# Four parity copies of the keys and 32-row score matmuls in six banks, in an eight-core block of attention and experts

## Chip, cores and metric

The kernel runs on all 8 cores of one Trainium2 chip, as one program without communication between the cores: core c takes half (128) of the 256 tokens of batch c // 2. The metric is the device time of the slowest core, in microseconds (us).

## What is computed

Cut to what matters here (`x` is 4 x 256 x 256; 16 experts, 16 heads of width 16):

```python
x = x + L0_xattn(ctx_512, layernorm(x))          # top-76 mask on 256x256 similarities
x = x + L0_ffn(layernorm(x))                     # 16 experts, gate/up 256->512, down 256->256
# L1 cross attention, the stage that the change touches
qh = heads(layernorm(x) @ Wq.T); kh, vh = heads(split(ctx_512 @ Wkv.T))
scores = einsum('bhqd,bhkd->bhqk', qh, kh) / sqrt(16)
attn = softmax(where(causal, scores, -big))
x = x + einsum('bhqk,bhkd->bhqd', attn, vh) @ Wout.T
# L1 ffn: the LAST token's normalised row goes through four dense steps (a vector chain),
# its result is gated per token, then a last layernorm
thought = layernorm(x)[:, -1] @ agg_w + agg_b
for _ in range(4): thought += gelu(layernorm(thought) @ d1_w + d1_b) @ d2_w + d2_b
out = layernorm(x + sigmoid(x @ gate_w + gate_b) * (thought @ bc_w + bc_b))
```

## The kernel before

Every core computes its 128 tokens and, beside them, the last token of its batch (a 129th column), since the vector chain of the last stage starts from it. All synchronisation is by hand: each engine has one program, and counts on semaphores say what it waits for. An engine works strictly in the order in which its program is written.

**First stage and experts.** After the first attention and a norm, a loop over 16 experts runs on all engines. TensorE computes `gate_up(e)` (L428, fp32 16 matmuls, L448; experts 1 to 3 in split fp16, L445) and, three experts later, `down(e-3)` (L451, fp32 8 matmuls, L466), which waits for `h` of that expert. VectorE's loop (L1105 to L1129) does in expert step e, in this order: `gates(e)` (two instructions, L1069), `ups(e)` (a clip, L1075), `products(e-2)` (`h`, L1089, which `down(e-2)` waits for), `scored(e)` (L1081), then what was put there to fill: `keys_in_rows(hd)` (L1097) and `chunk(i)` (L1091), the low half of a piece of the weights of the last stages. ScalarE does the swish, the up bias and the high halves of those chunks.

**Keys.** The keys are `k16`, 256 features (2 tiles of 128 partitions) by 256 keys, in a high and a low fp16 part. A tile holds 8 heads of 16 partitions. A head's scores need only its 16 rows, so the kernel makes for each head a copy `km` of the tile in which every other head's rows are zero, and multiplies the whole tile of queries by it. The 16 high copies are made by VectorE (L1101, steps 6 to 15 of the expert loop), the 16 low ones by GpSimd (POOL) (L961), after `k16`'s and the values' low halves (L952, L954). After them POOL's program has three instructions on the bias rows (L965 to L967), and then waits for the next norm. `km` lies over the weights of experts 0 to 2, which are used up by then.

**Last stages.** What each engine does after the experts is written out as a text in `orders()` (L71). `scores(j)` (L542) does heads 2j and 2j+1 in one PSUM bank: three matmuls over 128 rows and 512 columns (high times high, low keys, low queries, L552) and a fourth that adds the causal mask (L553). It waits for all key copies, and from j = 3 on for the exponentials of the bank's last user, as there are three score banks (L278). VectorE takes the two maxima (L1259, L1260), ScalarE the exponentials (L853), TensorE transposes them (`turn(j)`, L570, four banks, L281), ScalarE and VectorE split them (L862, L1264), and `values(j)` (L580) multiplies by the values. Between these lie the steps of the last token's chain: `last_query` (L668), `last_scores` (L639), `last_values` (L651), `last_column` (L658), `last_project` (L668), `aggregate`, and four times `first` and `second` (L678, L698, L685), with VectorE's `last_x3`, `x3_variance`, `thought` and so on (L1177 to L1223) and POOL's powers (L972). The beginning of TensorE's text is

```python
"own_spread last_query last_scores own_q last_turn last_values scores.0 scores.1 scores.2 last_column scores.3 "
"scores.4 scores.5 last_project scores.6 scores.7 aggregate turn.0 turn.1 turn.2 values.0 turn.3 first.0 values.1 "
```

and VectorE's, which the change leaves as it is,

```python
"... own_q last_values maxima.0 maxima.1 maxima.2 last_column maxima.3 maxima.4 maxima.5 last_x3 maxima.6 maxima.7 "
"x3_variance aggregate turn.0 thought turn.1 variance.0 first.0 turn.2 activations.0 turn.3 gelu_low.0 turn.4 ..."
```

## Time and profile before

| | |
|---|---|
| median of 3 runs | 134.99 us (134.91 to 135.03) |
| the profiled execution's own time | 134.83 us |
| its span on the slowest core (core 6) | 133.0 us |
| spans of the 8 cores | 131.1 to 133.0 us |
| TensorE busy | 85% of the span, 1143 matmuls |
| VectorE busy | 74%, 339 instructions |
| ScalarE busy | 46% |
| POOL busy | 32%, 65 instructions |

The span is from the first to the last instruction of a core; 1.83 us of the profiled execution's time lie around it. Engines in the rows: PE is TensorE (PEld its weight loads), DVE VectorE, ACT ScalarE, POOL GpSimd. Busy matmul time is modelled from starts, and matmuls overlap: their durations add up to more than the time they take, so the distance between starts is the safer number.

### The profile page before, as it was taken

To read this page: it belongs to the slowest core of one execution; us is meant where nothing else is said; L and a number is where in the kernel's file an instruction comes from. 1 tells how busy PE (TensorE), PEld (TensorE's weight loads), DVE (VectorE), ACT (ScalarE), POOL (GpSimd) and SP (SyncE) were. 2 spreads that over 40 slices of the span, in tenths; PEclk is the share of its full clock that TensorE was granted. 3 is DMA by queue.
4 is the path that set the end of the run, shared out by engine and by line. 5 is a ranking of instruction groups with operands and counts; after the bars stand their busy time and mean duration, and the time that the engine had idled before them with its cause. 6 is when DMAs were issued, how large, how long until landed. Compare 5 with 4: busy or idle time off the path is not lost.

```text
span 133.0 us, 3071 instructions; the slowest of 8 cores (131.1 to 133.0 us)
## 1 busy us (share of the span) xinstructions
PE 112.8 (85%) x1143; PEld 88.2 (66%) x1143; DVE 98.3 (74%) x339; ACT 61.1 (46%) x146; POOL 43.1 (32%) x65
## 2 busy tenths in 40 slices
PE   6899999889989996558599998979999699696930
PEld 1466736649889996558599998766445589474610
DVE  0179996447665599999999987365689989779451
ACT  3108798516785643422446665202077983110200
POOL 3104989820001299999600000020000110117101
PEclk9999999999999999999869999995999999555555
DMA  2999999999999995211623200000000000000001
GB/s 69 160 300 286 336 347 298 342 371 316 342 344 341 337 314 150 79 24 59 150 86 94 68 0 0 0 5 0 0 0 5 2 0 5 5 0 5 0 0 39
DMA packets 5072, 17.56 MB, mean 132 GB/s; under 512 B 705, under 2 KB 1025, under 8 KB 5058
## 3 DMA queue, kind: packets, MB, share of 16 engines
q1 hardware_dynamic: 5058, 17.37, 41.9%
q8 instruction: 9, 0.15, 0.4%
q14 instruction: 5, 0.04, 0.1%
HBM read 17.24 MB, written 0.13 MB: 131 GB/s over the span
## 4 chain that ended last, share of the span: by engine, by line
PE 58%; DVE 23%; issue 11%; POOL 3%; ACT 3%; POOLq 1%; DVEq 0%
PE bank L448 12%; PE bank L330 8%; PE bank L466 8%; DVE chain L1094 4%; PE bank L445 3%; DVE g L1069 2%; PE bank L552 2%; DVE mx L1259 2%; DVE slots L1101 2%; DVE h L1089 2%; PE bank L678 2%; PE bank L570 2%; PE bank L361 2%; PE bank L374 2%; PE bank L377 1%
## 5 line engine op out<-in xcount | busy, mean ns | idle before, releaser
L448 PE MATMUL bank<-xn,slots 128*128 128x129 f32 x208 | 27.0, 285 | 0.0
L448 PEld LDWEIGHTS bank<-xn,slots 128*128 128x128 f32 x208 | 25.7, 201 | 0.0
L466 PE MATMUL bank<-h,slots 128*128 128x129 f32 x104 | 14.3, 284 | 6.4 <-DVE h L1089 6.4
L466 PEld LDWEIGHTS bank<-h,slots 128*128 128x128 f32 x104 | 12.6, 193 | 7.3 <-DVE h L1089 7.3
L789 ACT ACTIVATE t<-g 128x258 f32<-128x258 f32 x16 | 6.7, 417 | 19.9 <-DVE g L1069 19.9
L330 PE MATMUL bank<-ones 128*128 128x512 f16 x41 | 14.0, 485 | 1.5 <-POOL mhalf L891 1.2
L1069 DVE TENSOR_SCALAR g<-bank,gb 128x129 f32<-128x129 f32 x32 | 9.7, 344 | 4.6 <-PE bank L448 3.2
L1094 DVE SCALAR_TENSOR_TENSOR chain<-stage,chain 128x512 f16<-128x512 f32 x13 | 11.4, 892 | 0.7 <-ACT chain L817 0.7
L972 POOL TENSOR_TENSOR crstd<-cvar,mhalf 128x1 f32<-128x1 f32 x5 | 2.7, 548 | 28.0 <-DVE cvar L1196 28.0
L961 POOL TENSOR_TENSOR slots<-k,pack 128x256 f16<-128x256 f16 x16 | 11.5, 756 | 0.0
L780 ACT ACTIVATE u<-bank,ub 128x129 f32<-128x129 f32 x32 | 9.8, 358 | 0.9 <-PE bank L448 0.8
L908 POOL TENSOR_TENSOR slots<-slots 128x1536 f16<-128x1536 f32 x3 | 9.3, 3104 | 0.3 <-ACT slots L730 0.3
L330 PEld LDWEIGHTS bank<-ones 128*128 128x128 f16 x41 | 4.7, 122 | 6.9 <-issue 3.3
L1081 DVE TENSOR_TENSOR u<-u,scB 128x258 f32<-128x258 f32 x16 | 8.8, 558 | 0.6 <-ACT scB L810 0.6
L942 POOL TENSOR_TENSOR rstd<-vare,mhalf 128x2 f32<-128x2 f32 x2 | 1.4, 708 | 23.1 <-DVE vare L1029 23.1
L853 ACT ACTIVATE slots<-bank,nb 128x256 f32<-128x256 f32 x16 | 6.7, 473 | 4.5 <-DVE nb L1260 4.4
L1089 DVE TENSOR_TENSOR h<-t,u 128x258 f32<-128x258 f32 x16 | 8.3, 523 | 0.0
L817 ACT ACTIVATE chain<-stage 128x512 f16<-128x512 f32 x13 | 7.7, 613 | 0.0
L949 POOL TENSOR_TENSOR hh<-h,hh 128x258 f16<-128x258 f32 x3 | 2.0, 652 | 17.0 <-ACT hh L793 17.0
L1003 DVE MAX8 top<-scB 128x8 f32<-128x256 f32 x18 | 6.7, 412 | 0.0
L552 PE MATMUL bank<-slots,q 128*128 128x512 f16 x24 | 6.5, 380 | 0.0
L1007 DVE MATCH_REPLACE8 scB<-top,scB 128x256 f32<-128x256 f32 x16 | 6.4, 408 | 0.0
(257 smaller groups left out, 230.4 us busy)
## 6 DMA issues: line engine op xcount, KB each, us to landing
slots<-in_experts SPq DMA_DIRECT2D x16, 768.0 KB, 18.5
stage<-in_chain SPq DMA_DIRECT2D x13, 256.0 KB, 4.0
pack<-in_pack SPq DMA_DIRECT2D x1, 607.0 KB, 8.4
late<-in_late SPq DMA_DIRECT2D x1, 256.0 KB
xT<-in_xT SPq DMA_DIRECT2D x1, 129.0 KB, 2.3
wkv<-in_wkv SPq DMA_DIRECT2D x1, 128.0 KB, 3.2
out_x<-slots SPq DMA_DIRECT2D x1, 128.0 KB, 1.8
ctx<-in_ctx SPq DMA_DIRECT2D x1, 96.2 KB, 2.3
```

The lines of the kernel that those rows point to most:

```text
L330: pe.matmul(b[:, :], ones16[:, :], ones16[:, :].unsqueeze(1).broadcast_to([P, 4, P]), start=True, stop=True)
L448: mm = pe.matmul(o, w32(e, which, kt, m), xn[:, kt, :], start=(kt == 0), stop=(kt == KT - 1))
L466: mm = pe.matmul(o, w32(e, 2, kt, m), h[:, e % RING, kt, :], start=False, stop=(last and m == kt == KT - 1))
L552: pe.matmul(scores_bank(j)[:, :], q16[:, qp, 2 * j // HPT, :], km[:, kp, two, :], start=(n == 0), stop=False)
L780: act.activation(u[:, e % RING, m, :], bank[2 + e % 2][:, m * TC:(m + 1) * TC], ACT.Identity, scale=scale, bias=ub1[:, e, m:m + 1]).then_i ...
L817: act.activation(chain16[:, 0, c], stage_chunks[:, i % NSTAGE, :], ACT.Copy, scale=WS).then_inc(chain_hi, 1)
L908: pool.tensor_tensor(w[:, WE:2 * WE], split_stage(i), w[:, 0:WE], ALU.subtract).then_inc(w_lo, 1)
L961: pool.tensor_tensor(km[:, 1, hd, :], k16[:, 1, hd // HPT, :], const("hmask")[:, hd % HPT:hd % HPT + 1].broadcast_to([P, SEQ]), ALU.mult). ...
L1069: dve.tensor_scalar(g[:, e % RING, m, :], bank[e % 2][:, m * TC:(m + 1) * TC], gb[:, e, m:m + 1], GLIM * scale, ALU.add, ALU.min).then_inc ...
L1081: dve.tensor_tensor(u[:, e % RING], u[:, e % RING], over(scB[:, e, :]), ALU.mult).then_inc(u_scored, 1)
L1089: dve.tensor_tensor(h[:, e % RING], t[:, e % RING], u[:, e % RING], ALU.mult).then_inc(h_done, 1)
L1094: dve.scalar_tensor_tensor(chain16[:, 1, c], stage_chunks[:, i % NSTAGE, :], WS, chain16[:, 0, c], ALU.mult, ALU.subtract).then_inc(chain_ ...
```

## The change

The keys get four copies in place of sixteen, each in a high and low part taken together: for each tile, one with the rows of the even heads alone and one with those of the odd heads (`kpar`, index r). VectorE makes them with four instructions of 128 x 512 (two parts by two parities), in steps 7 and 9 of the expert loop; POOL makes none. A score bank j now takes the 32 rows (partitions 32(j%4) on) of tile j // 4 that hold heads 2j and 2j+1: the same three products, of 32 rows and 512 columns. The mask matmul becomes the first of the bank, in a step of its own (`masks`). Banks are handled in batches of 3, 3 and 2, in each batch product by product with the banks inside. Six banks hold scores, and the turned exponentials go to banks 2, 3, 5 and 0. `kpar` takes the place of one expert's weights in place of three.

```diff
@@ -46,12 +46,12 @@
 VW = HD + 1
 PS = 1024.0
 FIRST_CHUNK = 5
-KM_FIRST = FIRST_SPLIT + NSPLIT + 2
+KEYS_AT = FIRST_SPLIT + NSPLIT + 1
 LAG = 3
 NSTAGE = 4
 
 
-PACK = {"identsel": TC, "othersel": TC, "mask": SEQ, "hmask": HPT, "hmask2": KT * NH, "headrows": D, "pick": NE, "rbias": NE,
+PACK = {"identsel": TC, "othersel": TC, "mask": SEQ, "parity": 2, "hmask2": KT * NH, "headrows": D, "pick": NE, "rbias": NE,
         "rw": KT * NE, "gub": NE * 4, "bdown": D, "in_gamma": KT, "in_beta": KT, "pn_gamma": KT, "pn_beta": KT,
         "d1_b": HT, "agg_b": KT, "d2_b": KT}
@@ -73,8 +73,8 @@
 
     text = {
         "pe": (
-            "own_spread last_query last_scores own_q last_turn last_values scores.0 scores.1 scores.2 last_column scores.3 "
-            "scores.4 scores.5 last_project scores.6 scores.7 aggregate turn.0 turn.1 turn.2 values.0 turn.3 first.0 values.1 "
+            "own_spread last_query masks.0 last_scores own_q last_turn last_values scores.0 masks.1 scores.1 last_column "
+            "last_project masks.2 scores.2 aggregate turn.0 turn.1 turn.2 values.0 turn.3 first.0 values.1 "
             "turn.4 turn.5 values.2 turn.6 second.0 values.3 values.4 values.5 turn.7 first.1 values.6 values.7 second.1 "
             "own_turn first.2 own_x3 second.2 first.3 own_norm_turn gates second.3 broadcast "),
         "act": (
@@ -161,9 +161,9 @@
         mx, nb, rs = sb("mx", [P, NH]), sb("nb", [P, NH]), sb("rs", [P, NH])
 
         flat = slots[:, :, :].rearrange("p e c -> p (e c)")
-        km = flat[:, 0:NH * SEQ].bitcast(F16).rearrange("p (a h c) -> p a h c", a=2, h=NH)
-        km_experts = -(-NH * SEQ // WE)
-        base = km_experts * WE
+        kpar = flat[:, 0:KT * 2 * SEQ].bitcast(F16).rearrange("p (a k r c) -> p a k r c", a=2, k=KT, r=2)
+        kpar_experts = -(-KT * 2 * SEQ // WE)
+        base = kpar_experts * WE
         pr = flat[:, base:base + NH * SEQ].rearrange("p (h c) -> p h c", h=NH)
         pT = flat[:, base + NH * SEQ:base + 2 * NH * SEQ].bitcast(F16).rearrange("p (a h k c) -> p a h k c", a=2, h=NH, k=2)
         places = [flat[:, base + 2 * NH * SEQ + n * KT * P:base + 2 * NH * SEQ + (n + 1) * KT * P] for n in range(8)]
@@ -213,8 +213,8 @@
             "up_mm", "gate_mm", "u_raw", "u_done", "u_scored", "g_done", "swish_done", "h_done", "hhi_done", "hlo_done", "acc_mm"))
         chain_hi, chain_lo = sem("chain_hi"), sem("chain_lo")
 
-        k_lo, kmhi_ready, kmlo_ready, xn_hi, xn_lo, q_mm, q_hi, q_ready = (sem(n) for n in (
-            "k_lo", "kmhi_ready", "kmlo_ready", "xn_hi", "xn_lo", "q_mm", "q_hi", "q_ready"))
+        k_lo, kpar_ready, xn_hi, xn_lo, q_mm, q_hi, q_ready = (sem(n) for n in (
+            "k_lo", "kpar_ready", "xn_hi", "xn_lo", "q_mm", "q_hi", "q_ready"))
         qlast_ready, last_mm, last_max, last_exp, last_turned, last_out = (sem(n) for n in (
             "qlast_ready", "last_mm", "last_max", "last_exp", "last_turned", "last_out"))
         s_mm, s_max, p_exp, pT_mm, phi_ready, plo_ready, o_mm = (sem(n) for n in (
@@ -275,11 +275,14 @@
 
         NP = NH // 2
 
+        BATCH = 3
+        batches = [range(i, min(NP, i + BATCH)) for i in range(0, NP, BATCH)]
+
         def scores_bank(j):
-            return bank[j % 3]
+            return bank[(0, 1, 2, 3, 5, 4, 0, 1)[j]]
 
         def turn_bank(j):
-            return bank[(j + 3) % 4]
+            return bank[(2, 3, 5, 0)[j % 4]]
 
         run_order = orders()
@@ -539,18 +542,33 @@
                                        start=(n == 0), stop=(n == len(terms) - 1))
                 mm.then_inc(q_mm, 1)
 
-            def scores(j):
+            def masks(b):
+
+                for j in batches[b]:
+                    if j == 3:
+
+                        pe.wait_ge(x2t_ready, 1)
+                    elif j == 4:
+
+                        pe.wait_ge(xn_hi, 1)
+                    elif j == 5:
+
+                        pe.wait_ge(q_ready, 1)
+                    elif j >= 6:
+
+                        pe.wait_ge(p_exp, 2 * (j - 6) + 2)
+                    pe.matmul(scores_bank(j)[:, :], identb[:, :], over(maskb[:, :]), start=True, stop=False)
+
+            def scores(b):
 
                 pe.wait_ge(q_ready, 1)
-                pe.wait_ge(kmhi_ready, NH)
-                pe.wait_ge(kmlo_ready, NH)
-                if j >= 3:
-
-                    pe.wait_ge(p_exp, 2 * j - 4)
-                two = slice(2 * j, 2 * j + 2)
+                pe.wait_ge(kpar_ready, 2 * 2)
                 for n, (kp, qp) in enumerate(((0, 0), (1, 0), (0, 1))):
-                    pe.matmul(scores_bank(j)[:, :], q16[:, qp, 2 * j // HPT, :], km[:, kp, two, :], start=(n == 0), stop=False)
-                pe.matmul(scores_bank(j)[:, :], identb[:, :], over(maskb[:, :]), start=False, stop=True).then_inc(s_mm, 1)
+                    for j in batches[b]:
+                        rows_ = slice(j % 4 * 32, j % 4 * 32 + 32)
+                        mm = pe.matmul(scores_bank(j)[:, :], q16[rows_, qp, j // 4, :], kpar[rows_, kp, j // 4, :, :], start=False, stop=(n == 2))
+                        if n == 2:
+                            mm.then_inc(s_mm, 1)
 
             def turn(j):
@@ -558,9 +576,6 @@
                 if j >= 4:
 
                     pe.wait_ge(plo_ready, j - 3)
-                elif j == 0:
-
-                    pe.wait_ge(x2t_ready, 1)
                 else:
 
                     pe.wait_ge(p_exp, 2 * max([i for i in range(NP) if scores_bank(i) is turn_bank(j)]) + 2)
@@ -574,6 +589,9 @@
 
                 pe.wait_ge(plo_ready, j + 1)
                 pe.wait_ge(vlo_ready, 1)
+                if j == 0:
+
+                    pe.wait_ge(p_exp, 12)
                 for hd in (2 * j, 2 * j + 1):
                     terms = three(2)
                     for n, (kt, vp, pp) in enumerate(terms):
@@ -709,7 +727,7 @@
                    "last_column": last_column, "last_project": lambda: product("wout", column, 2), "aggregate": lambda: normed("agg", 1, KT, D),
                    "first": lambda k: normed("d1", k + 2, HT, HID), "second": second,
                    "broadcast": broadcast,
-                   "own_spread": lambda: norm_spread(2), "own_q": own_q, "scores": scores, "turn": turn, "values": values, "own_turn": own_turn,
+                   "own_spread": lambda: norm_spread(2), "own_q": own_q, "masks": masks, "scores": scores, "turn": turn, "values": values, "own_turn": own_turn,
                    "own_x3": lambda: own_project("wout", bank[1], o16, o_hi, o_lo).then_inc(x3_mm, 1), "own_norm_turn": own_norm_turn, "gates": gates}
             for name, args in run_order["pe"]:
                 run[name](*args)
@@ -947,19 +965,12 @@
                 if split(e - 2):
                     pool.wait_ge(hhi_done, e - 1 - FIRST_SPLIT)
                     pool.tensor_tensor(hh[:, (e - 2) % RING, 1], h[:, (e - 2) % RING], hh[:, (e - 2) % RING, 0], ALU.subtract).then_inc(hlo_done, 1)
-                if e == KM_FIRST - 1:
+                if e == KEYS_AT:
                     pool.wait_ge(kv_ready, 1)
                     pool.tensor_tensor(k16[:, 1], kT[:, :, :], k16[:, 0], ALU.subtract).then_inc(k_lo, 1)
                     pool.wait_ge(vhi_ready, 1)
                     pool.tensor_tensor(vcols[:, 1, :, :, 0:HD], val64[:, :, :].rearrange("p k (h v) -> p k h v", h=NH), vcols[:, 0, :, :, 0:HD],
                                        ALU.subtract).then_inc(vlo_ready, 1)
-                for hd in range(NH):
-                    if KM_FIRST + hd * (NE - 1 - KM_FIRST) // NH == e:
-
-                        pool.wait_ge(k_lo, 1)
-                        pool.wait_ge(acc_mm, km_experts)
-                        pool.tensor_tensor(km[:, 1, hd, :], k16[:, 1, hd // HPT, :], const("hmask")[:, hd % HPT:hd % HPT + 1].broadcast_to([P, SEQ]),
-                                           ALU.mult).then_inc(kmlo_ready, 1)
 
             pool.wait_ge(in_late, 32)
             link("pool", pool, pool.tensor_scalar(rows64[:, :], rows[:, :], WS, None, ALU.mult))
@@ -1094,12 +1105,11 @@
                 dve.scalar_tensor_tensor(chain16[:, 1, c], stage_chunks[:, i % NSTAGE, :], WS, chain16[:, 0, c],
                                          ALU.mult, ALU.subtract).then_inc(chain_lo, 1)
 
-            def keys_in_rows(hd):
+            def keys_of(kp, par):
 
                 dve.wait_ge(k_lo, 1)
-                dve.wait_ge(acc_mm, km_experts)
-                dve.tensor_scalar(km[:, 0, hd, :], k16[:, 0, hd // HPT, :], const("hmask")[:, hd % HPT:hd % HPT + 1], None,
-                                  ALU.mult).then_inc(kmhi_ready, 1)
+                dve.wait_ge(acc_mm, kpar_experts)
+                dve.tensor_scalar(kpar[:, kp, :, par, :], k16[:, kp], const("parity")[:, par:par + 1], None, ALU.mult).then_inc(kpar_ready, 1)
 
             dve.wait_ge(const_ready, 1)
             for e in range(NE + 2):
@@ -1121,9 +1131,9 @@
                 if e == 3:
                     products(1)
                     scored(3)
-                for hd in range(NH):
-                    if KM_FIRST + hd * (NE - KM_FIRST) // NH == e:
-                        keys_in_rows(hd)
+                if e in (KEYS_AT + 2, KEYS_AT + 4):
+                    for par in range(2):
+                        keys_of((e - KEYS_AT - 2) // 2, par)
                 for i in range(NCHUNK):
                     if FIRST_CHUNK + i * (NE - 1 - FIRST_CHUNK) // NCHUNK == e:
                         chunk(i)
@@ -1353,7 +1363,7 @@
             "identsel": np.concatenate([sel, np.eye(P, dtype=f)], 1),
             "othersel": np.concatenate([sel_other, np.zeros((P, P), f)], 1),
             "mask": np.where(order[None, :] <= own[:, None], f(0), f(NEG)),
-            "hmask": (i[:, None] // HD == np.arange(HPT)[None, :]).astype(f),
+            "parity": (i[:, None] // HD % 2 == np.arange(2)[None, :]).astype(f),
             "hmask2": (i[:, None, None] // HD + HPT * np.arange(KT)[None, :, None] == np.arange(NH)[None, None, :]).astype(f).reshape(P, -1),
             "headrows": (i[:, None] == np.arange(D)[None, :] // HD).astype(f),
             "pick": ((i[:, None] % 32 == e[None, :]) & (i[:, None] < 64)).astype(f),
```

## Rows read from the trace of the kernel before

**Rows 1.** Cores: span and mean granted clock of two of the eight.

```profile
core 4: 131.1 us, clock 0.925
...
core 6: 133.0 us, clock 0.900
```

**Rows 2.** Windows, core 6: busy time by engine, then PE clock, DMA share, GB/s.

```profile
51.70:56.10 4.40, 2.95 (x26) 2.76 (x25) 4.40 (x10) 1.45 (x4) 4.40 (x7) 1.00 0.26 72
...
64.70:69.30 4.60, 4.60 (x26) 4.60 (x27) 4.44 (x11) 1.91 (x6) 0.94 (x1) 0.63 0.42 109
...
89.80:93.00 3.20, 3.08 (x20) 2.06 (x20) 1.66 (x7) 0.73 (x2) 0.00 (x0) 0.55 0.00 0
```

**Rows 3.** Timeline, core 6, PE in the experts: start, us, engine, line.

```profile
51.06 1.16 PE L466 MATMUL bank<-h,slots 128*128 128x129 f32 x8 [1.26 <-DVE h L1089]
...
69.10 1.06 PE L466 MATMUL bank<-h,slots 128*128 128x129 f32 x8
...
71.78 1.06 PE L466 MATMUL bank<-h,slots 128*128 128x129 f32 x8
```

**Rows 4.** Timeline, core 6, DVE, one expert step while POOL works.

```profile
51.69 1.20 DVE L1101 TENSOR_SCALAR slots<-k,pack 128x256 f16<-128x256 f16 x2
52.81 1.12 DVE L1094 SCALAR_TENSOR_TENSOR chain<-stage,chain 128x512 f16<-128x512 f32 x1
53.85 0.60 DVE L1069 TENSOR_SCALAR g<-bank,gb 128x129 f32<-128x129 f32 x2
...
54.57 0.83 DVE L1089 TENSOR_TENSOR h<-t,u 128x258 f32<-128x258 f32 x1
...
56.08 1.20 DVE L1101 TENSOR_SCALAR slots<-k,pack 128x256 f16<-128x256 f16 x2
```

**Rows 5.** Timeline, core 6, POOL in the experts.

```profile
50.07 11.53 POOL L961 TENSOR_TENSOR slots<-k,pack 128x256 f16<-128x256 f16 x16
61.57 1.93 POOL L965 TENSOR_SCALAR rows<-rows 1x512 f32<-1x512 f32 x1
...
64.42 1.21 POOL L967 TENSOR_TENSOR rows<-rows 1x512 f16<-1x512 f32 x1
```

**Rows 6.** Timeline, core 6, DVE, one expert step after POOL is done.

```profile
73.02 0.42 DVE L1089 TENSOR_TENSOR h<-t,u 128x258 f32<-128x258 f32 x1
...
73.70 0.48 DVE L1101 TENSOR_SCALAR slots<-k,pack 128x256 f16<-128x256 f16 x2
...
74.69 0.61 DVE L1069 TENSOR_SCALAR g<-bank,gb 128x129 f32<-128x129 f32 x2
```

**Rows 7.** Timeline, core 6, PE from the scores on.

```profile
89.86 1.45 PE L639 MATMUL bank<-k,qlast 128*16 128x256 f16 x6 [0.68 <-DVE qlast L1154]
...
94.20 0.82 PE L552 MATMUL bank<-slots,q 128*128 128x512 f16 x3
94.86 0.38 PE L553 MATMUL bank<-maskb,identb 128*128 128x512 bf16 x1
95.07 0.81 PE L552 MATMUL bank<-slots,q 128*128 128x512 f16 x3
...
102.14 0.24 PE L678 MATMUL bank<-parts,chain 128*128 128x1 f16 x4
...
102.44 0.63 PE L570 MATMUL bank<-pack,slots 128*128 128x128 f32 x4
...
106.14 0.54 PE L678 MATMUL bank<-parts,chain 128*128 128x1 f16 x16
...
115.46 0.67 PE L588 MATMUL bank<-pack,slots 128*128 128x128 f32 x2
```

**Rows 8.** Timeline, core 6, DVE from the scores on.

```profile
95.27 0.69 DVE L1259 TENSOR_REDUCE mx<-bank 128x2 f32<-128x512 f32 x1 [0.31 <-PE bank L553]
...
98.50 0.69 DVE L1259 TENSOR_REDUCE mx<-bank 128x2 f32<-128x512 f32 x1 [0.35 <-PE bank L553]
...
103.37 0.15 DVE L1194 COPY cmean<-bank 128x2 f32<-128x2 f32 x1
```

## Prediction

> **What bounds the kernel now.** I read the page first, then the windows by stage. TensorE is the busiest engine, but between 48 and 66 us it isn't what the others wait for. In one expert step of 4.40 us VectorE and POOL are busy throughout and TensorE for 2.95 [rows 2]. The timeline of TensorE shows the same: `down` of an expert starts behind an idle gap that `h` of VectorE ends (the first row) [rows 3]. Later, from 69 us on, one `down` follows the other in 2.68 us (the last two) [rows 3] and TensorE has no gap: that is its own pace.
>
> Why is VectorE slow there? Compare one step during and one after POOL's work. During it, two key copies take 1.12 us, the chunk 1.04, `gates` and clip 0.72, `h` with `scored` 1.51, together 4.39, all as distances of starts [rows 4]. After it, `h` with `scored` take 0.68, two key copies and the chunk together 0.99 [rows 6]; with 0.72 for `gates` and clip that is 2.39. The instructions that read PSUM hardly differ (0.60 and 0.61), those that read SBUF take twice as long. The slow stretch ends as POOL falls silent at 65.63 (64.42 + 1.21) [rows 5]. So the 11.53 us of POOL's key copies [rows 5] cost VectorE its pace, and with it everyone else.
>
> Then the clock: the granted clock of the slowest core is 0.63 (partly 1.2 in place of 2.4 GHz) in 64.7 to 69.3 us, behind those gaps, and 0.55 in 89.8 to 93.0 [rows 2]. Core 4, with the higher mean clock, is 1.9 us shorter [rows 1].
>
> After the experts the last token's chain is the path, with VectorE's maxima as the toll: a bank costs TensorE 0.87 us, four matmuls of 0.217 [rows 7], and VectorE about as much. It even idles 0.31 and 0.35 us before the first and the fourth maxima [rows 8].
>
> **Part 1: POOL's sixteen low copies go, VectorE makes four copies instead of sixteen.** Nothing changes up to 50.07 us. There POOL goes on with the bias rows, which take 4.06 us (61.57 to 65.63), so it is done at 54.13 and not at 65.63 [rows 5]. VectorE at 51.69 has no keys to copy [rows 4]: chunk to 52.73, `gates` and clip to 53.45, `h` (0.83 at the slow pace) to 54.28. `down(5)` then starts at 54.3 and not at 55.46. From here POOL is silent, and VectorE's step is 2.39 us less two copies, plus two larger ones in steps 7 and 9. A copy of 128 x 512 isn't in the trace. Bounds: 0.24 us, as one of half its size [rows 6], and 0.48, twice that. I take 0.3. The step is then 2.39 − 0.4 + 0.6 = 2.6 us at most, under TensorE's 2.68, so `down(6)` to `down(8)` follow at TensorE's pace: 54.3 + 0.1 (the first `down` behind a gap is a tenth longer) + 3 x 2.68 = 62.4, where `down(8)` starts at 69.10 now [rows 3]. **−6.7 us.** The rest of the loop runs at TensorE's pace before and after. In this sum the clock doesn't fall near 65, since the gaps before are gone but two; that alone is at most the 1.9 us by which core 4 is shorter, and 5 us would be left. With copies of 0.48 us `h` is late by some 0.3 us twice: −6.1. With nothing left of the slowdown even before 54.1, −7.3.
>
> Who else moves? The chunks come at the same steps, so SP's nine waiting transfers are issued earlier with them, and each is wanted four chunks later, several us. The weights of all experts are there: the DMA share is already down to 0.26 at 52 us [rows 2]. The key copies' place is one expert's in place of three, so VectorE waits for less. The constants are 6 columns smaller; nothing.
>
> **Part 2: the mask matmuls first.** `masks.0`, three times 0.217 = 0.65 us, lies in the 0.68 us in which TensorE waits for the last query (the first row) [rows 7]. At the low clock it takes 1.3 and delays `last_scores` by 0.6. It may also keep that clock up. I cost it at nothing, with −0.5 to +0.6. `masks.1` is 0.65 us on TensorE while VectorE has three banks of maxima to take, at 0.85 each; covered. `masks.2` waits for the exponentials of pairs 0 and 1, behind it are `scores.2` and the chain's `aggregate`; those exponentials are over by 98 us and `aggregate` waits for VectorE until 101 (VectorE's fourth to sixth maxima and the step after them): nothing.
>
> **Part 3: 32-row scores.** No row shows matmuls side by side. One end: three matmuls of different rows and banks pass together, 0.217 us a round, a batch of three in 0.65. Other end: one behind the other, 1.95. I take nearly together, since the only thing the three share is the instruction stream: different rows of the array, different banks. Bank 0 is then complete 0.65 us after the start instead of 0.87, and VectorE starts at 95.05 instead of 95.27 [rows 8]. Behind three maxima (2.6 us) and the column (0.35) the fourth maximum comes at 98.0, with its bank waiting, instead of 98.50; **−0.5**. It carries to `x3_variance` (103.37 to 102.85) [rows 8].
>
> The Trainium skill (TensorE: Matmul & The Clock Gate, Part 3) gives a measured 3.07 times for four such row tiles of 512 columns. By it, as an estimate, a batch would be some 0.8 us and the gain 0.1 smaller. No run here shows it yet.
>
> **Part 4: six score banks.** Now `turn.1` and `turn.2` wait for banks that the last exponentials leave, and `first.0` is queued behind them, `values.0` and `turn.3`, at 106.14 [rows 7]. With banks 3 and 5 both turns go out at 102 to 103. `values.0` now also waits for six pairs of exponentials (bank 4 held pair 5); they end at some 101.5, and it isn't ready before 104.4 anyway. `turn.3` still waits for pair 6. So `first.0` is behind `values.0` and one turn (4 x 0.12 us [rows 7]) and starts at 105.3: **−0.8** in all, the 0.5 included. From there ScalarE, VectorE and TensorE have all moved by 0.5 to 0.9, and nothing that could take it back is late.
>
> **Sum.** 134.83 − 6.7 − 0.8 = 127.33 us for the profiled execution; the median of the runs is 0.16 above it, so **127.5**.
>
> **Rivals.**
>
> *A. The clock falls in the attention.* TensorE loses 5.2 us of full score streams (24 x 0.217) and gets gaps of about 1.4 us, before `aggregate` and before `values.0`; now it has no such gap there. The clock fell near 65 behind such gaps [rows 2, 3]. At the low clock a transpose takes 0.24 in place of 0.12 us (two of them take what four took, at 115.46 and 102.44) [rows 7]; 32 of them are 3.8 us more, of which I count half on the path, and 0.4 for other matmuls: 129.8. For it: fewer streamed columns. Against it: the f32 turns are still there. Chance 0.22.
>
> *B. The three row groups don't pass together.* The first maximum then comes at 94.27 + 7 x 0.217 = 95.8, and `last_column` stands behind `masks.1` and a batch of 1.95 us, at 98.9 in place of 97, with the fourth maximum behind it at 99.75 in place of 98.50. +1.25 us, of which part 4 gives 0.3 back: +0.9 instead of −0.8, so 129.2. Chance 0.12.
>
> *C. Every change between full-height and 32-row matmuls drains the array.* A 512-column matmul lasts 0.38 us where the next starts after 0.217 [rows 7], so a drain would cost 0.16. There are six such changes in three batches, 1.0 us if none is covered: 128.5. The covered part is larger, as TensorE isn't what VectorE waits for once the first bank is there. Chance 0.08. The Trainium skill has this as a rule (TensorEngine Tiling (Array Packing), Key Properties): changing the mode drains the engine. By that rule, as an estimate, the sum would be 127.8 with two changes uncovered.
>
> *D. The slowdown of VectorE stays.* If it came from something else in 48 to 66 us (the transfers, say), only the keys' 1.12 us in three steps would go: −2.5, 131.7. Against it: the DMA share is 0.26 in a step that is slow throughout [rows 2], and the end of the slowness is POOL's end [rows 5, 6]. Chance 0.05.
>
> *E. Slower.* The clock falls with the first batch of 32-row matmuls, as those count for little, and stays down from 94 us through all of the attention, with row groups in line. Then each of the 24 score matmuls is 0.43 us (10.4 in place of 5.2), and the turns 3.8 more, all on the path; with 1.0 for masks, that is +10.0 against −6.7, and part 4's gain is gone: 138.3. It decides from +6.7 us on. Against it: much of this work lies beside VectorE's, and the clock rose again at 93 behind small matmuls. Chance 0.02.
>
> **How the numbers follow.** Forecast 0.51. Its own range is 126.4 to 128.4 (copies, masks, pace). For 8 in 10 I go from 126.2 to 130.0, which takes in A, B and C. 0.2% (0.27 us) is what a measurement can tell here: faster 0.97, same 0.01, slower 0.02.
>
> **What would show it.** Right: POOL silent from about 54 us on, `h` and chunks at 0.42 and 0.69 us from then on; `down(8)` near 62.4; no low clock near 65; four copies of 0.3 us; starts of the three matmuls of a round within some 0.05 us; VectorE without idle time from the first to the last maxima; `first.0` some 7.5 us earlier than now. Wrong: VectorE's durations still doubled after 55 us, TensorE waiting for `h` at each `down`, score starts 0.2 us apart, or a clock under 0.9 in the stretch of the turns.

## The result, and the profile after

The changed kernel takes 128.47 us (median of four, 127.47 to 128.92) against 135.01 for the kernel before on the same chip; the ratio is 0.950, interval 0.944 to 0.956. The forecast was 127.5, range 126.2 to 130.0. The profiled execution took 127.47 us, its span is 125.5. Two later jobs gave 0.952 (0.948 to 0.956) each. (One chip ran most executions with the clock of one die held lower; comparisons leave those out, and for e6 and e8 too few others were left for a ratio.)

The cores (first to last instruction, mean granted clock) are no longer told apart by a fall near 65 us, as they were in [rows 1]:

```profile
core 0: 125.5 us, clock 0.881
...
core 3: 124.4 us, clock 0.893
...
core 6: 124.4 us, clock 0.901
core 7: 125.3 us, clock 0.846
```

TensorE in the experts, core 0 (start, us, engine, line; in brackets the idle time before and what ended it), to be read against [rows 3]. Between the first and the last of these rows lie four experts, now in 11.10 us (on core 6 too) instead of 18.04 (51.06 to 69.10), and from the third `down` on there is no gap:

```profile
50.64 1.16 PE L469 MATMUL bank<-h,slots 128*128 128x129 f32 x8 [1.25 <-DVE h L1100]
...
53.60 1.16 PE L469 MATMUL bank<-h,slots 128*128 128x129 f32 x8
...
56.38 1.06 PE L469 MATMUL bank<-h,slots 128*128 128x129 f32 x8
...
61.74 1.06 PE L469 MATMUL bank<-h,slots 128*128 128x129 f32 x8
```

Not all of that is VectorE's pace. Four cores of the kernel before (0, 1, 6 and 7) had the fall of the clock near 65 us. On core 4, which kept its clock, the same four experts took 16.96 us:

```profile
50.65 1.16 PE L466 MATMUL bank<-h,slots 128*128 128x129 f32 x8 [1.25 <-DVE h L1089]
...
67.61 1.16 PE L466 MATMUL bank<-h,slots 128*128 128x129 f32 x8 [0.41 <-DVE h L1089]
```

So of the 6.9 us on core 6, 5.9 are the experts at full clock and 1.1 the fall.

VectorE in the same stretch. It shows one `h` of 1.38 us, then two of the four new copies in 0.60, and from there on the quick pace of [rows 6] and not that of [rows 4]:

```profile
52.17 1.38 DVE L1100 TENSOR_TENSOR h<-t,u 128x258 f32<-128x258 f32 x1
...
53.80 0.60 DVE L1112 TENSOR_SCALAR slots<-k,pack 128x512 f16<-128x512 f16 x2
54.33 0.68 DVE L1105 SCALAR_TENSOR_TENSOR chain<-stage,chain 128x512 f16<-128x512 f32 x1
...
55.65 0.42 DVE L1100 TENSOR_TENSOR h<-t,u 128x258 f32<-128x258 f32 x1
```

POOL, to [rows 5]: the bias rows follow at once, and then nothing until the norm.

```profile
49.66 1.53 POOL L976 TENSOR_SCALAR rows<-rows 1x512 f32<-1x512 f32 x1
...
52.07 1.19 POOL L978 TENSOR_TENSOR rows<-rows 1x512 f16<-1x512 f32 x1
80.07 0.71 POOL L960 TENSOR_TENSOR rstd<-vare,mhalf 128x2 f32<-128x2 f32 x1 [26.81 <-DVE vare L1040]
```

TensorE from the masks on, core 0, to [rows 7]:

```profile
81.69 0.81 PE L560 MATMUL bank<-maskb,identb 128*128 128x512 bf16 x3
82.50 0.82 PE L657 MATMUL bank<-k,qlast 128*16 128x256 f16 x6
...
86.28 0.82 PE L569 MATMUL bank<-slots,q 32*128 32x512 f16 x9
87.04 0.82 PE L560 MATMUL bank<-maskb,identb 128*128 128x512 bf16 x3
87.79 0.82 PE L569 MATMUL bank<-slots,q 32*128 32x512 f16 x9
...
92.73 0.27 PE L696 MATMUL bank<-parts,chain 128*128 128x1 f16 x4 [1.33 <-DVE parts L1190]
...
93.30 2.80 PE L585 MATMUL bank<-pack,slots 128*128 128x128 f32 x12
...
97.46 0.61 PE L696 MATMUL bank<-parts,chain 128*128 128x1 f16 x16
```

The reader is to see three things. Six matmuls of `last_scores` take 0.82 us, not 1.45: the clock hasn't fallen here. A batch of nine score matmuls is over after 0.76 us (86.28 to 87.04), where nine took 1.95 by the old spacing. And twelve transposes take 2.80 us, nearly twice what [rows 7] give for twelve (0.12 us each): here the clock is down, behind the gap of 1.33 us. The windows of the same core say when (busy us by engine, then the granted clock, DMA share, GB/s):

```profile
90.00:92.00 2.00, 1.40 (x16) 0.36 (x12) 1.93 (x5) 1.78 (x6) 0.00 (x0) 1.00 0.00 0
92.00:94.00 2.00, 1.20 (x16) 1.12 (x17) 1.86 (x12) 1.29 (x4) 0.00 (x0) 0.54 0.00 0
94.00:96.00 2.00, 2.00 (x10) 1.70 (x8) 1.83 (x8) 2.00 (x6) 0.55 (x1) 0.50 0.04 8
```

All eight cores fell to 0.50 there. Cores 2, 3, 4 and 6 were back at 1.00 by some 98 us, cores 0, 1 and 5 soon after 102; core 7 still had 0.50 at 110.

VectorE in the scores, core 0, to [rows 8]. None of the maxima has idle time before it:

```profile
87.14 0.69 DVE L1269 TENSOR_REDUCE mx<-bank 128x2 f32<-128x512 f32 x1
...
89.79 0.68 DVE L1269 TENSOR_REDUCE mx<-bank 128x2 f32<-128x512 f32 x1
...
94.52 0.16 DVE L1204 COPY cmean<-bank 128x2 f32<-128x2 f32 x1
```

From the first score matmul to `x3_variance` it is 8.24 us (86.28 to 94.52) instead of 9.17 (94.20 to 103.37).

The safest measure of the attention is the time from the first score matmul to the end of the core's span. Before, it was 38.8 us on core 4, in a span of 131.1, and 38.8 to 38.9 on all eight cores. In the changed kernel it is 37.6 on core 6, in a span of 124.4, where the clock soon came back, and 39.7 on core 7, where it stayed down. The first score matmuls of core 4 before and core 6 after:

```profile
92.25 0.82 PE L552 MATMUL bank<-slots,q 128*128 128x512 f16 x3
```

```profile
86.76 0.82 PE L569 MATMUL bank<-slots,q 32*128 32x512 f16 x9
```

### The profile page after: what moved, and what is told of

The parts are those of the page before. It is cut to its first block, busy times and chain, and to the rows that moved or that the text cites. A ratio compares the mean times of both kernels' runs of the same rounds, so it can differ in the third digit from the quotient of the medians.

```text
span 125.5 us, 3005 instructions; the slowest of 8 cores (124.4 to 125.5 us)
## 1 busy us (share of the span) xinstructions
PE 109.5 (87%) x1143; PEld 86.6 (69%) x1143; DVE 89.9 (72%) x327; ACT 60.9 (49%) x146; POOL 31.1 (25%) x49
## 4 chain that ended last, share of the span: by engine, by line
PE 63%; DVE 19%; issue 10%; POOL 4%; ACT 1%; POOLq 1%; DVEq 0%
PE bank L451 16%; PE bank L469 9%; PE bank L333 8%; DVE mx L1269 4%; PE bank L448 3%; PE bank L585 3%; PE bank L696 2%; PE bank L364 2%; PE bank L598 2%; PE bank L377 2%; PE bank L380 1%; DVE h L1100 1%; PE bank L339 1%; PE bank L703 1%; DVE g L1080 1%
## 5 line engine op out<-in xcount | busy, mean ns | idle before, releaser
L451 PE MATMUL bank<-xn,slots 128*128 128x129 f32 x208 | 25.6, 276 | 0.0
L451 PEld LDWEIGHTS bank<-xn,slots 128*128 128x128 f32 x208 | 24.2, 191 | 0.0
L469 PE MATMUL bank<-h,slots 128*128 128x129 f32 x104 | 13.8, 278 | 1.6 <-DVE h L1100 1.6
L1105 DVE SCALAR_TENSOR_TENSOR chain<-stage,chain 128x512 f16<-128x512 f32 x13 | 9.7, 763 | 1.4 <-ACT chain L835 0.7
L585 PE MATMUL bank<-pack,slots 128*128 128x128 f32 x32 | 7.6, 408 | 0.0
L1092 DVE TENSOR_TENSOR u<-u,scB 128x258 f32<-128x258 f32 x16 | 6.6, 422 | 0.6 <-ACT scB L828 0.6
L880 ACT ACTIVATE slots<-bank 128x512 f16<-128x512 f32 x8 | 4.7, 596 | 3.4 <-PE bank L585 3.4
```

The lines of the kernel that those rows point to most:

```text
L451: mm = pe.matmul(o, w32(e, which, kt, m), xn[:, kt, :], start=(kt == 0), stop=(kt == KT - 1))
L469: mm = pe.matmul(o, w32(e, 2, kt, m), h[:, e % RING, kt, :], start=False, stop=(last and m == kt == KT - 1))
L585: mm = pe.transpose(turn_bank(j)[:, c:c + P], pr[:, hd, kt * P:(kt + 1) * P], ident)
L1105: dve.scalar_tensor_tensor(chain16[:, 1, c], stage_chunks[:, i % NSTAGE, :], WS, chain16[:, 0, c], ALU.mult, ALU.subtract).then_inc(chain_ ...
```

## The experiments

Three questions: is it POOL's work that held VectorE up, and is that the whole of the gain; what do the 32 rows, the banks and the masks each give; and what did the fall of the clock in the attention cost.

**e1: the kernel before without POOL's low copies.**

```diff
-                        pool.tensor_tensor(km[:, 1, hd, :], k16[:, 1, hd // HPT, :], ...).then_inc(kmlo_ready, 1)
-                pe.wait_ge(kmlo_ready, NH)
-                    pe.matmul(..., q16[:, qp, 2 * j // HPT, :], km[:, kp, two, :], ...)
+                    pe.matmul(..., q16[:, qp, 2 * j // HPT, :], km[:, 0, two, :], ...)
```

> The kernel before with POOL's sixteen low copies left out, and nothing else of the change; the low-key product of the scores reads the high copies instead, so the scores lose their low key part, with the same number of matmuls. Theory P (POOL's copies hold VectorE up, two instructions with two SBUF inputs or two ports at a time): POOL is silent from about 54 us on, VectorE's h goes back to 0.42 us there, down(8) starts near 62.5 instead of 69.1, and the time is 134.99 - 6.7 = 128.3 us (127.8 to 129). Rival D (the slowness comes from the transfers or from VectorE's own sixteen copies): h stays at 0.83 until about 65 us, time 134 to 135.

130.0 us, ratio 0.964 (0.959 to 0.970). The mechanism came as expected: `down(4)` starts at 50.71 us and `down(8)` at

```profile
62.23 1.06 PE L466 MATMUL bank<-h,slots 128*128 128x129 f32 x8
```

on core 6, 11.52 us later, with all sixteen of VectorE's own copies still there; they are worth the 0.4 us that are left to the changed kernel's 11.10. Rival D is out. But the time is 4.8 us shorter and not 6.7, outside what I had expected. The cores tell why:

```profile
core 0: 125.7 us, clock 0.923
...
core 6: 127.9 us, clock 0.866
```

Core 0, whose clock stayed up into the last stage, is 5.4 us shorter than core 4 of the kernel before (131.1), whose clock did too: the 5.4 us by which the four experts got shorter (16.96 to 11.52). The 6.7 of core 6 contained a fall of the clock. And core 6 fell to the low clock here too, where `last_scores` and the first scores are:

```profile
83.00:88.00 5.00, 4.72 (x24) 2.46 (x24) 2.10 (x7) 0.85 (x2) 0.00 (x0) 0.52 0.00 0
```

and is 2.2 us behind core 0. Five of the eight cores fell in that stretch, as five did in the kernel before. The slowest core sets the time, so a fall on any core takes back what all have won.

**e5: the changed kernel with sixteen instructions back on POOL.**

```diff
+                pe.wait_ge(spare_done, NH)
...
+                for hd in range(NH):
+                    if KEYS_AT + 1 + hd * (NE - 2 - KEYS_AT) // NH == e:
+                        pool.wait_ge(k_lo, 1)
+                        pool.wait_ge(acc_mm, 3)
+                        pool.tensor_tensor(spare[:, hd, :], k16[:, 1, hd // HPT, :], ...).then_inc(spare_done, 1)
```

> The changed kernel with sixteen two-input instructions of 128 x 256 put back on POOL in the places of the old low copies; they write where nothing is read, and the scores wait for them as the kernel before waited for its low copies. Theory P (POOL's instructions hold VectorE's up): VectorE is slow until about 65 us again, down(8) starts near 68 instead of 62, time 133.5 to 134.5 us. Rival D (the slowness came from elsewhere): POOL's work costs nothing, time as the changed kernel, 128.5.

The profiled execution took 133.98 us, ratio 0.990 (0.984 to 0.996). (e2, the same with a tile of its own for what POOL writes, needs more SBUF than there is and has no result.) VectorE's `h` and TensorE's `down(8)`, core 6:

```profile
58.40 0.83 DVE L1109 TENSOR_TENSOR h<-t,u 128x258 f32<-128x258 f32 x1
```

```profile
67.79 1.16 PE L471 MATMUL bank<-h,slots 128*128 128x129 f32 x8 [1.28 <-DVE h L1109]
```

With POOL's work back, the four experts take 16.24 us on core 6 (51.55 to 67.79), and most of the gain is gone, though nobody uses what POOL writes. e1 and e5 show from both sides that the time lay in POOL's two-input instructions beside VectorE's. The clock is at 1.00 from 62 to 70 us on all eight cores of e5, although the gaps before each `down` are back: such gaps don't always bring the fall that four cores had before, and what else it takes is open.

**e9: everything but the 32 rows.** POOL's copies are left out as in e1, with the same substitution of the high copies for the low ones. VectorE keeps its sixteen copies, which cost the same 0.4 us in the experts as in e1.

```diff
-    q16[rows_, qp, j // 4, :], kpar[rows_, kp, j // 4, :, :]
+    q16[:, qp, j // 4, :], km[:, 0, 2 * j:2 * j + 2, :]
```

> Everything of the change but the 32 rows: mask matmuls first, six banks, batches of three in the same order, but each score matmul over all 128 rows with one masked copy of the keys for each head (the low copies are left out as in e1, so POOL is free; the low-key product reads the high copies). It differs from e1 in the order of the attention alone, and from the changed kernel in the height of 24 matmuls. Theory R (row groups pass together): here a batch of nine takes 1.95 us instead of 0.75, the first maximum comes 1.5 us after the first score matmul instead of 0.86, the fourth comes about 1.2 us later after the first than in the changed kernel, and the time is 129.5 to 130.5. Rival: VectorE's maxima are the toll in any case, and the time is the changed kernel's, 128.5.

130.52 us, ratio 0.965 (0.961 to 0.970), beside 128.54 of the changed kernel in the same job. TensorE and VectorE, core 5:

```profile
86.83 2.12 PE L568 MATMUL bank<-slots,q 128*128 128x512 f16 x9
88.78 0.81 PE L560 MATMUL bank<-maskb,identb 128*128 128x512 bf16 x3
89.43 2.11 PE L568 MATMUL bank<-slots,q 128*128 128x512 f16 x9
```

```profile
88.55 0.69 DVE L1273 TENSOR_REDUCE mx<-bank 128x2 f32<-128x512 f32 x1 [0.95 <-PE bank L568]
...
92.38 0.68 DVE L1273 TENSOR_REDUCE mx<-bank 128x2 f32<-128x512 f32 x1
```

Core 3, one whose clock stayed up through the attention, its first score matmul and its span:

```profile
86.71 2.12 PE L568 MATMUL bank<-slots,q 128*128 128x512 f16 x9
```

```profile
core 3: 126.3 us, clock 0.919
```

A batch takes 1.95 us, the first maximum comes 1.72 us after the first score (0.86 in the changed kernel), the fourth 5.55 us after it (3.51). From the first score to the end it is 39.6 us on core 3 (86.71 to 126.3), against 37.6 on core 6 of the changed kernel: the 32 rows are worth 2.0 us, in this order of work. The new order alone costs 0.8 us, as the kernel before has 38.8. So the rows and the order together give 1.2 us. In the ratios of e1 and e9, 0.964 and 0.965, this doesn't show, since five cores of e1 lost time to the low clock at `last_scores` and none of e9 did. The batches need the short matmuls.

**e3: bank by bank.** Does it matter that neighbours in the queue use different rows?

```diff
-                for n, (kp, qp) in enumerate(((0, 0), (1, 0), (0, 1))):
-                    for j in batches[b]:
+                for j in batches[b]:
+                    for n, (kp, qp) in enumerate(((0, 0), (1, 0), (0, 1))):
```

> The changed kernel with the score matmuls in the other order: for each bank its three products one behind the other, so that neighbours in the queue use the same 32 rows. If neighbours of different rows pass together and those of the same rows don't, a batch of nine takes about 1.5 to 1.95 us instead of 0.75, the first maximum comes 0.0 to 0.2 us earlier or later (bank 0 is complete after three matmuls, 0.65 us) and the fourth is unchanged or up to 1 us late; time within +1 us of the changed kernel, as VectorE is the toll: 128.5 to 129.5. If the row groups never overlapped (rival B), the order would change nothing in the starts of the batch.

128.2 us, ratio 0.952 (0.947 to 0.958): as the changed kernel. The first 0.11 us of the first batch, score matmuls alone, in the changed kernel (core 0) and then in e3 (core 2) (TensorE's and its loads' busy time, with their counts):

```profile
86.28:86.39 0.11, 0.10 (x3) 0.11 (x6) 1.00 0.00 0
```

```profile
86.70:86.81 0.11, 0.10 (x3) 0.11 (x6) 1.00 0.00 0
```

In both, three matmuls have started. In e3's queue the first three use the same 32 rows. But the three that raise `s_mm`, each the last of its bank, are the last three of the nine to start (87.15, 87.16 and 87.17 us in the trace of core 2). In the order of the queue they would be the third, the sixth and the ninth. So the first ones of the other two banks went ahead of the first bank's second and third. The batch lasts 0.77 us here too (86.71 to 87.48). I had expected 1.5 to 1.95. The order by product is not what brings the overlap. The separate rows are, as e9 has the same banks without them; whether separate banks are needed too wasn't tested.

**e4: masks.0 behind last_values.**

```diff
-            "own_spread last_query masks.0 last_scores own_q last_turn last_values scores.0 ...
+            "own_spread last_query last_scores own_q last_turn last_values masks.0 scores.0 ...
```

> The changed kernel with masks.0 moved from ahead of last_scores to directly ahead of scores.0. Theory M: in its place it kept the clock at 1.00 in the stretch of last_scores and own_q (in the kernel before most cores fell to 0.5 there), and it was hidden. Moved, TensorE has only small matmuls there: the clock falls on most cores, last_scores takes 1.45 instead of 0.75 us, and scores.0 starts 0.65 us later besides, so the time is 1 to 1.8 us longer than the changed kernel's 128.5. Rival: the clock's fall there depended on the moment alone and not on the masks; then only 0.65 us is lost, 129.1.

129.59 us, ratio 0.966 (0.956 to 0.976). On core 2, the slowest, and on core 0:

```profile
82.55 1.45 PE L657 MATMUL bank<-k,qlast 128*16 128x256 f16 x6 [0.67 <-DVE qlast L1164]
```

```profile
82.68 0.82 PE L657 MATMUL bank<-k,qlast 128*16 128x256 f16 x6 [0.67 <-DVE qlast L1164]
```

The clock fell there on core 2 alone. On the seven other cores it stayed up without the masks, where I had expected most to fall. From `last_scores` to the first score it is 4.53 us on core 0 (82.68 to 87.21) instead of 3.78 (82.50 to 86.28), so the masks now cost 0.75 us on the path of every core. The whole cost is 1.1 us, with an interval that reaches down to nearly nothing: the time doesn't tell theory M from its rival, and the trace speaks more for the rival.

**e6: the same filler in the kernel before.**

```diff
-            "own_spread last_query last_scores own_q ...
+            "own_spread last_query filler last_scores own_q ...        # filler: keep_warm(3)
```

> The kernel before with three matmuls of 128 rows and 512 columns, whose result nobody reads, between last_query and last_scores, where the change puts masks.0. Theory M (masks.0 keeps the clock up there): the fall to 0.5 at 89 to 93 us is gone on all cores, last_scores takes 0.75 in place of 1.38 us where it fell before, and the time is 0.3 to 0.9 us shorter, 134.1 to 134.7. Rival: the fall depends on something else, it stays, and the filler costs 0 to 0.6 us.

There is no ratio. But on cores 0 to 3, 6 and 7 the six matmuls of `last_scores` last 0.27 us each, as here on core 0, where five of eight cores of the kernel before had 0.42:

```profile
L639 PE MATMUL bank<-k,qlast x6: 273/273/276, 90.6 to 91.2; 128*16 128x256 f16 x6
```

None of these six cores fell, and none of eight in e9, the changed kernel and e3, all with three 512-column matmuls at that place; in the kernel before and e1, without them, five of eight fell. That speaks for theory M. e4 speaks against it as the whole account, with one fall in eight. So the matmuls there help to hold the clock up, something else decides too, and this stays open. What the filler is worth in the kernel before wasn't measured.

**e7, e12: the changed kernel again; e8, e10: with fillers in its gaps.** `keep_warm(n)` issues n matmuls of 512 columns whose result nobody reads.

```diff
+            def warm(i):
+                if i < 3:
+                    pe.wait_ge(p_exp, (6, 12, 2)[i])
+                else:
+                    pe.wait_ge(plo_ready, NP)
+                keep_warm((5, 5, 3, 3)[i], bank[(2, 4, 0, 3)[i]])
-            "last_project masks.2 scores.2 aggregate turn.0 turn.1 turn.2 values.0 ...
+            "warm.2 last_project masks.2 scores.2 warm.0 aggregate turn.0 turn.1 turn.2 warm.1 values.0 ...
```

> The changed kernel as it is, on the same chip as its variants. 128.5 us, and the granted clock falls to 0.5 somewhere in 90 to 97 us on most cores, for 3 to 9 us. Where it falls longest the core is last: cores with a mean clock under 0.87 are 1 us or more longer than those over 0.89.

> The changed kernel with unread matmuls of 512 columns in TensorE's three gaps of the attention stage: three ahead of last_project, five ahead of aggregate, five ahead of values.0, each behind a wait for exponentials that are long done. Theory C (rival A of the prediction: the gaps that faster scores leave let the clock fall, and that costs the slowest core 1 us): no core falls under 1.00 between 84 and 103 us, and the time is 127.3 to 127.8. Rival: the work that the fall slows down is covered by VectorE, or the fillers stand in the way themselves: no gain, 128.3 to 129.

> The kernel of e8_fillers_in_gaps again, on another chip, for its time: 126.7 to 127.4 us against 128.3 of the changed kernel (ratio to the kernel before 0.938 to 0.945 instead of 0.950), if what the first run showed on eight cores holds in every run. If it was luck of one run, 128 to 129.

> The changed kernel once more, as the base line of the three above on the same chip: 128.3 to 128.6 us.

e7 has the ratio 0.952 (0.948 to 0.956), e12 gave 128.54 us, 0.952 (0.948 to 0.956). All cores of both fell, as in the first profile. In e12 cores 0 and 2, back at full clock by 98 us, are 124.4 and 124.3 us long; cores 1, 3 and 6, still at 0.50 at 106 us, 126.2 or 126.3. The long fall costs 1.9 us more than the short one. e8 took 126.75 us, and e10, on another chip, 126.73 us, ratio 0.941 (0.936 to 0.946). Windows of e10's core 0, and TensorE on its core 3:

```profile
90.00:103.00 13.00, 12.24 (x231) 9.21 (x228) 12.21 (x52) 10.11 (x24) 1.10 (x2) 1.00 0.01 3
103.00:106.00 3.00, 1.97 (x67) 1.78 (x64) 2.57 (x12) 0.59 (x3) 0.54 (x1) 0.84 0.02 5
```

```profile
91.97 1.25 PE L333 MATMUL bank<-ones 128*128 128x512 f16 x5
93.36 0.25 PE L703 MATMUL bank<-parts,chain 128*128 128x1 f16 x4
93.92 1.51 PE L592 MATMUL bank<-pack,slots 128*128 128x128 f32 x12
```

The gap is filled, `aggregate` isn't late, and twelve transposes take 1.51 us instead of 2.80. All eight cores lie between 123.4 and 124.5 us, and none fell before 102. From the first score to the end core 0 takes 37.6 us, as much as core 6 of the changed kernel with its short fall: that one cost nothing. The fillers compute nothing and give 1.8 us. Theory C holds in its mechanism, and I had its price too low (127.3 to 127.8). In two of e10's five executions, of 127.71 and 127.51 us, one core was still 125.5 us long or more, with a mean clock of 0.885. Which of the three gaps has to be filled wasn't measured.

**e11: fillers in the last stage too.**

```diff
-            "own_turn first.2 own_x3 second.2 first.3 ...
+            "own_turn warm.3 first.2 own_x3 second.2 warm.3 first.3 ...        # warm.3: three matmuls each
```

> The kernel of e8 with three more unread matmuls ahead of first.2 and of first.3, where every run so far is at the low clock from about 106 us on. If fillers there hold the clock, the chain's small matmuls go faster by 0.1 us each step and the two projections by 0.6, of which the path sees 0.3 to 0.8: 126.0 to 126.6 us. If they stand in the way of the chain or don't reach to lift the clock: 127 to 127.8.

127.20 us, ratio 0.942 (0.939 to 0.945), no better than e10. Core 1, one of the slowest:

```profile
107.28 1.49 PE L333 MATMUL bank<-ones 128*128 128x512 f16 x3
```

They run at the low clock themselves, 0.43 us apart, don't lift it, and stand in the way: from `second.1` to `first.2` it is 2.72 us on this core (105.84 to 108.56), in e8 1.90 (106.15 to 108.05). Three of them at a time don't bring the clock back once it is down; whether more would wasn't tried.

## Why the prediction was right, and where it was off

**The bound** was read rightly. VectorE's doubled durations beside POOL's work were the cause (e1, e5), and with POOL silent TensorE set its own pace.

**Part 1** had −6.7 us on core 6. The four experts take 11.10 us instead of 18.04, −6.9. The fall near 65 us was 1.1 of it, where I had bounded it by 1.9, and 5.9 are left, where I had 5. The copies of 128 x 512 took 0.27 us apart (two in 0.60, 53.80 to 54.33) where I took 0.3. `h` of expert 5 is held up by POOL's last bias instruction until 53.5 us, and `down(5)` starts right behind it, 2.96 us behind `down(4)` where I had 3.2.

**Part 2** was costed at nothing, between −0.5 and +0.6. From the end of the experts to the first score matmul core 6 needs 9.43 us (77.33 to 86.76) where it needed 9.99 (84.21 to 94.20): −0.6, the better end. But core 4, whose clock hadn't fallen at `last_scores`, needed 9.43 before as well (82.82 to 92.25). So the masks were hidden and cost nothing, and the −0.6 is the clock alone; that the masks keep it up is only in part shown (e4, e6).

**Part 3.** Row groups pass together, a round of three each 0.22 us, as taken. The first maximum comes 0.86 us after the first score (1.07 before), and the fourth 3.51 us after it (4.30), −0.8 for my −0.5. The maxima also run 0.80 us apart instead of 0.87: I had taken 0.87 for VectorE's pace as well, but it was TensorE's, four matmuls a bank, and VectorE had followed it. The 3.07 times that the Trainium skill has measured for four row tiles (TensorE: Matmul & The Clock Gate, Part 3) would be, as an estimate, some 0.8 us a batch; this case has 0.76 for three tiles with the change of mode, and 1.95 at full height.

**Part 4** had −0.8 together with part 3. It is −1.2 on cores whose clock soon came back, and lost on the others. On core 6 from the first score to `second.0` it is 14.00 us (86.76 to 100.76) instead of 15.22. On core 0 it is 15.50 (86.28 to 101.78). `first.0` starts at 97.46 there, 11.2 us after the first score where I had 11.1; on core 6 it is 10.7.

**The term that failed is rival A's.** I gave the fall of the clock 0.22 and 2.3 us, and put it beside the forecast. It happened in every profile of the changed kernel, on every core, and the prediction had named a clock under 0.9 in the turns as a sign of being wrong. The shortest falls cost nothing; the long ones cost 2.1 us from the first score to the end (39.7 instead of 37.6), and as the slowest core sets the time, the executions spread from 127.47 to 129.13 us. The forecast of 127.5 is the kernel's best execution; the median lies 1.0 above it. That it lies no further off is partly luck. Without the long fall the kernel is shorter than I forecast: e10 takes 126.7 us, and core 6 won 8.6 us (133.0 to 124.4) where my sum had 7.5, with some 0.2 more in part 1, 0.6 in part 2 and 0.4 in parts 3 and 4. The missed gain and the missed fall cancel in part. The evidence for the fall was in my own text, gaps of 1.4 us where there had been none; I should have made it the likeliest case.

**Rival B** is out (0.76 us a batch; e9 shows what it would have cost, 2.0 us). **Rival C**: the switch exists and is small. From the last round of scores to the mask matmul behind it there is 0.10 us more than the spacing (87.04 − 86.28 − 3 x 0.22), and as much from masks to scores (87.79 − 87.04 − 3 x 0.217); at full height, in e9, nothing (88.78 + 0.65 = 89.43). The rule of the Trainium skill that a change of the tiling mode drains the engine (TensorEngine Tiling (Array Packing), Key Properties) agrees with this, at 0.10 and not 0.16 us. **D** is out. **E**, the slower case: the low clock came and on some cores lasted through the attention, but it cost 2.1 us and not 10, and the scores themselves were at full clock.

## What to carry to other kernels

When an engine off the critical path is busy through exactly the stretch in which another's instructions on SBUF take twice as long, take its work away first: that was most of this gain, and the matmuls that the change is named for gave 1.2 us together with their new order. Faster matmuls leave gaps that can bring the low clock, so put useful or unread matmuls into them while the clock is still up. Compare cores of the same clock history before you credit a gain to an edit: here 1.1 of 6.9 us in the experts and all of part 2's 0.6 were the clock's. On many cores the slowest sets the time, so count such a fall as something that some core will have.

## What I hadn't expected

- Bank by bank, with each row group's three matmuls neighbours in the queue, the three groups still ran side by side (e3, 0.77 us for nine). The Trainium skill (TensorE: Matmul & The Clock Gate, Part 3) has matmuls start and end strictly in program order. Here three had started within 0.11 us, and the last one of each bank started behind all the others, so a later one of free rows passed an earlier one of busy rows. The measurement decides, for 32-row matmuls in different banks. The sentence ahead of the prediction that an engine works strictly in the order of its program doesn't hold for these matmuls across row groups.
- POOL's instructions don't all hold VectorE up for as long as they run. While L976 (one input, one partition) ran from 49.66 to 51.19, `h` at 49.76 took 0.83 us, but the next two-input instruction of VectorE, at 50.51, took 0.42. Beside L978 (two inputs, one partition) one took 1.38. Why isn't shown.
